# Second graph attention layer: order of the first norms, the weights' low parts and the turns of h1 tiles

**Profile.** How to read it: one execution, slowest core, us unless ns; L and a number is a source line. 1 busy time by engine, 2 the same in 40 slices (tenths; PEclk the granted TensorE clock), 3 DMA queues, 4 the chain that set the end, 5 groups by cost and what they waited for, 6 DMA issues and landing times.

```text
span 1190.3 us, 20787 instructions
## 1 busy us (share of the span) xinstructions
PE 1085.8 (91%) x7873; PEld 910.2 (76%) x7873; DVE 993.9 (84%) x1698; ACT 654.5 (55%) x1070; POOL 145.4 (12%) x155
## 2 busy tenths in 40 slices
PE   6887679988898898799999999999989999999996
PEld 3443556666666666699999899999978888788885
DVE  6988999999999999894884799999797765277864
ACT  6444989999899999422200377676712311232431
POOL 1000000000000000000036021020500025321111
PEclk9999879999999999999999999999989999999998
DMA  3011302020202110653045510204052024245111
GB/s 140 27 62 47 130 2 87 1 88 1 87 5 84 38 55 7 219 176 126 28 142 195 208 43 2 80 1 142 2 177 67 28 78 168 78 147 177 67 64 50
DMA packets 39858, 98.94 MB, mean 83 GB/s; under 512 B 4467, under 2 KB 17147, under 8 KB 39765
## 3 DMA queue, kind: packets, MB, share of 16 engines
q1 hardware_dynamic: 39766, 97.66, 24.1%
HBM read 70.74 MB, written 26.90 MB: 82 GB/s over the span
## 4 chain that ended last, share of the span: by engine, by line
PE 59%; DVE 25%; issue 10%; ACT 3%; DVEq 1%; DMA 1%; POOL 0%; SPq 0%; POOLq 0%; ACTq 0%
PE psum L1005 13%; PE psum L922 13%; PE psum L970 12%; DVE R L1539 12%; PE psum L1033 9%; DVE R L1525 6%; PE psum L701 3%; PE psum L955 3%; PE psum L986 1%; ACT R L1154 1%; PE psum L805 1%; PE psum L1016 1%; ACT R L1170 1%; DVE LC L1503 1%; DVE R L1401 1%
## 5 line engine op out<-in xcount | busy, mean ns | idle before, releaser
L864 PE MATMUL psum<-ident,R 128*128 128x128 f32 (+3 forms) x1200 | 161.0, 284 | 45.1 <-ACT R L1154 44.9
L864 PEld LDWEIGHTS psum<-ident,R 128*128 128x128 f32 (+3 forms) x1200 | 130.7, 144 | 86.8 <-ACT R L1154 74.2
L1539 DVE CUSTOM_DVE_ANT_0 R<-R,LC 128x1250 f32<-128x1250 f32 x120 | 176.0, 1468 | 0.0
L1154 ACT ACTIVATE R<-R,row_max 128x1250 f32<-128x1250 f32 x120 | 161.4, 1345 | 5.2 <-DVE row_max L1539 4.0
L878 PE MATMUL psum<-R 128*64 128x256 f32 (+3 forms) x1200 | 149.5, 388 | 0.0
L1170 ACT COPY R<-psum 128x1280 f32<-128x1280 f32 x120 | 143.3, 1194 | 1.5 <-PE psum L864 1.5
L922 PE MATMUL psum<-w_hi,x1T_hi 128*128 128x256 f32 (+1 forms) x480 | 136.3, 284 | 2.7 <-issue 1.6
L922 PE MATMUL psum<-w_lo,x1T_hi 128*128 128x256 f32 (+1 forms) x480 | 135.0, 281 | 0.0
L922 PE MATMUL psum<-w_hi,x1T_lo 128*128 128x256 f32 (+1 forms) x480 | 134.9, 281 | 0.0
L1525 DVE SCALAR_TENSOR_TENSOR R<-R 128x1250 f32<-128x1250 f32 x80 | 122.5, 1532 | 0.0
L1986 POOL TENSOR_TENSOR rstd<-rstd,minus_half 128x1 f32<-128x1 f32 (+1 forms) x40 | 30.5, 763 | 712.2 <-DVE rstd L1552 712.2
(11 more groups left out here) (223 smaller groups left out, 2569.8 us busy)
## 6 DMA issues: line engine op xcount, KB each, us to landing
R<-rows_spill SPq DMA_DIRECT2D x20, 625.0 KB, 5.2
rowbuf<-rows_spill SPq DMA_DIRECT2D x14, 625.0 KB, 5.3
lc_spill<-LC SPq DMA_DIRECT2D x9, 625.0 KB
LC<-lc_spill SPq DMA_DIRECT2D x9, 625.0 KB, 5.8
res_spill<-colbuf SPq DMA_DIRECT2D x36, 128.0 KB, 2.4
R<-res_spill SPq DMA_DIRECT2D x9, 512.0 KB, 3.4
R<-in_x_dram SPq DMA_DIRECT2D x1, 3456.0 KB
res_spill<-R SPq DMA_DIRECT2D x9, 384.0 KB
```

Of the source, the lines that this page charges most:

```text
L864: last = e.transpose(turn0[r % 2][0:m, s, 0:n_dst], ring[0:n_dst, r % RING0, s * P:s * P + m], ident[0:n_dst, 0:n_dst])
L1154: e.activation(ring[0:m, r % RING0, :], ring[0:m, r % RING0, :], ACT.Exp, bias=row_max[0:m, r % RING:r % RING + 1], scale=-1.0, accum_out= ...
L1539: e.tensor_tensor_reduce(slot, slot, LC[0:m, i, :], 1.0, MIN_CEILING, ALU.add, ALU.min, row_max[0:m, r % RING:r % RING + 1]).then_inc(S.le ...
```

**Starting point.**

| what | before |
|---|---|
| three runs, us | 1192.18, 1194.26, 1196.44 (median 1194.26) |
| profiled execution, its own time | 1192.1 us |
| its span in the profile | 1190.3 us |
| mean granted TensorE clock | 0.976 |
| TensorE matmul busy | 1085.8 us, 91% |
| VectorE busy | 993.9 us, 84% |
| ScalarE busy | 654.5 us, 55% |
| GpSimd busy | 145.4 us, 12% |

**Task.**

```python
h = gat_conv(x, edge_index, W1, a_src1, a_dst1, b1, 4, 256, True)   # softmax over neighbours, 1250 x 1024
h = jax.nn.relu(layer_norm(h, g1, be1))
h = h + (x @ Wr1 + br1)
h1 = h                                                               # 1250 x 1024
h = gat_conv(h, edge_index, W2, a_src2, a_dst2, b2, 1, 768, False)  # begins with h1 @ W2
h = layer_norm(h, g2, be2)
h = h + (h1 @ Wr2 + br2)
```

**Change tried.** In TensorE's program `gemm2` takes the blocks k to be done, waits for W2's low parts block by block in product 0, and no longer waits there for the last unit's output. In products 0 to 8, 15 and 16 the next h1 tile is turned between blocks 0 to 3 and blocks 4 to 7. In VectorE's program the statistics of tile 0 move up by one unit, norm 0 stays in its place, norm 1 and the statistics of tiles 1 and 2 move behind the last unit, and in the rounds of the products each norm is done one tile ahead instead of two. In GpSimd's program the power of tile 0 follows the fourth low part of W2 and that of tile 1 the seventh, and the fifth and sixth low parts wait for two steps of VectorE.

```diff
--- before.py
+++ after.py
@@ -986,25 +986,29 @@
                     last = e.transpose(h1_psum(v)[:, k, 0:m], h_buf[0:m, i, k * P:(k + 1) * P], ident[0:m, 0:m])
                 last.then_inc(S.h1_turned, 1)
 
-            def gemm2(v):
+            def gemm2(v, ks):
                 i = v % NT
                 m = rows[i]
                 his, los = (w2_hi, w2_lo) if v < NT else (wr2_hi, wr2_lo)
-                e.wait_ge(S.h1T_lo, v + 1)
-                if i == 0:
-                    e.wait_ge(S.wr2_lo if v else S.w2_lo, KH)
-                if v < 2:
-                    e.wait_ge(S.h_conv, ROWS1)
-                elif v < NT + 2:
-                    e.wait_ge(S.xl2, v - 1)
-                else:
-                    e.wait_ge(S.base, v - 1 - NT)
-                for k in range(KH):
+                if ks[0] == 0:
+                    e.wait_ge(S.h1T_lo, v + 1)
+                    if v == NT:
+                        e.wait_ge(S.wr2_lo, KH)
+                    if v == 1:
+                        e.wait_ge(S.h_conv, ROWS1)
+                    elif 2 <= v < NT + 2:
+                        e.wait_ge(S.xl2, v - 1)
+                    elif v >= NT + 2:
+                        e.wait_ge(S.base, v - 1 - NT)
+                for k in ks:
+                    if v == 0:
+                        e.wait_ge(S.w2_lo, k + 1)
                     for step, (hs, ws) in enumerate(((h1T_hi, his), (h1T_hi, los), (h1T_lo, his))):
                         for c, w in halves:
                             last = e.matmul(acc2[v % 2][0:m, c:c + w], hs[v % 2][:, k, 0:m], ws[k][:, c:c + w],
                                             start=(k == 0 and step == 0), stop=(k == KH - 1 and step == 2))
-                last.then_inc(S.gemm2, 1)
+                if ks[-1] == KH - 1:
+                    last.then_inc(S.gemm2, 1)
 
             def turn_exp2(r):
                 n_dst = rows[r]
@@ -1049,13 +1053,19 @@
                 else:
                     turn_h1(0)
                 use1(r)
+            turn_amid2 = list(range(NT - 1)) + [NT + 5, NT + 6]
             for v in range(2 * NT):
-                if v + 1 < 2 * NT:
+                if v in turn_amid2:
+                    gemm2(v, range(KH // 2))
                     turn_h1(v + 1)
+                    gemm2(v, range(KH // 2, KH))
                 else:
-                    e.wait_ge(S.h1T_lo, 2 * NT)
-                    turn_exp2(0)
-                gemm2(v)
+                    if v + 1 < 2 * NT:
+                        turn_h1(v + 1)
+                    else:
+                        e.wait_ge(S.h1T_lo, 2 * NT)
+                        turn_exp2(0)
+                    gemm2(v, range(KH))
                 if v == NT + 4:
                     e.wait_ge(S.dots2, 2 * NT)
                     turn_row2(0)
@@ -1907,22 +1917,20 @@
                     elif (r + 1) % 2:
                         recip1(r, 2)
                     rest_exp1(r + 1)
-                if r == ROWS1 - 4:
+                if r == ROWS1 - 5:
                     h_stats(0)
                 if r == ROWS1 - 3:
                     h_norm(0)
-                    h_stats(1)
-                if r == ROWS1 - 2:
-                    h_norm(1)
-                    h_stats(2)
 
 
             for v in range(2 * NT):
                 rest_h1(v)
+                if v == 0:
+                    h_stats(1)
+                if v + 1 < NT:
+                    h_norm(v + 1)
                 if v + 2 < NT:
-                    h_norm(v + 2)
-                if v + 3 < NT:
-                    h_stats(v + 3)
+                    h_stats(v + 2)
                 if v in (6, 7, 8, 9):
                     rest_wr2(2 * (v - 6))
                     rest_wr2(2 * (v - 6) + 1)
@@ -2014,8 +2022,16 @@
             for k in range(KH):
                 e.wait_ge(S.w2_hi, k + 1)
                 e.wait_ge(S.leaky1, min(NT * (H1 - 1) + 7 + k, ROWS1))
+                if k == W2_EARLY:
+                    e.wait_ge(S.least1, ROWS1)
+                if k == W2_EARLY + 1:
+                    e.wait_ge(S.recip1, recips1(ROWS1 - 1) + 2)
                 e.tensor_tensor(w2_lo[k], w2_raw[k], w2_hi[k].bitcast(F32), ALU.subtract).then_inc(S.w2_lo, 1)
-            for i in range(NT):
+                if k == W2_EARLY - 1:
+                    norm_power(NT, 0)
+                if k == KH - 2:
+                    norm_power(NT + 1, 1)
+            for i in range(2, NT):
                 norm_power(NT + i, i)
             e.wait_ge(S.bias2_in, 3 * 16)
             e.tensor_tensor(br2_b, br2_b, be2_b, ALU.add).then_inc(S.bias2, 1)
```

**Predicted.** TensorE was taken to set the end, losing time only where it stands still. Gains of 8.9 us at the seam and 3.3 at two late turns, less 1.8 at product 9, gave 10.4 us: 1184.0 us, range 1180.5 to 1188.5.

**After the run.** The kernel needs nearly the same time, 0.4% less.

| what | before | changed |
|---|---|---|
| median of ten runs each, us | 1194.76 | 1190.24 |
| lowest and highest, us | 1192.18, 1198.41 | 1187.58, 1192.21 |
| ratio | | 0.996, 95% interval 0.9949 to 0.9971 |
| profiled execution, its own time | 1192.1 | 1190.49 |
| its span | 1190.3 | 1188.6 |

The account below looks back on a forecast made before the run.

Parts of the forecast that it names:

- The direction: Whole kernel: faster by over 0.3%, chance 0.92; within 0.3%, 0.05; slower by over 0.3%, 0.03.
- the main cause: Seam between attention units and products: VectorE's 5.77 us wait for tile 0's power goes; product 0 ends 8.9 us sooner.
- The norm of tile 0 starts at once and the last attention product some 7 us sooner, at full clock: At the seam: last attention product starts at about 861.3 instead of 868.56 us and takes some 3.6, not 6.29.
- Product 0 ends 8.9 us sooner: After the seam: product 0 ends near 875.2 instead of 884.1 us, including a pause of about 1 us for tile 1.
- Two turns no longer wait for the row scores: 3.3 us: Late products: waits of 2.2 us at 1013.7 and 0.8 at 1025.6, each with a 0.2 us longer turn, vanish.
- Product 9 waits about 1.8 us, as the attention vectors are loaded only behind norm 9: At product 9: loads land in 4.3 us, VectorE has 1.8 of other work before its dot products; about 1.8 lost.
- The mid-product turns cost nothing otherwise: Inside products: half a product, 4.2 us, covers copy and low part, 3.1 with the turn, so no cost.
- Nothing is lost behind the late turns: End of the products: the forecast had no loss there; it said the other turns should cost nothing.

Follow-up runs that it names:

- the two waits out: Changed kernel with GpSimd's eighth low part of W2 held until norm 1 is done and two dot products moved behind tile 9's low part: 1185.09 us against 1193.88, ratio 0.9915.

**Why the prediction was wrong.**

The direction was right and so was the main cause; the size was not. The forecast was 1184.0 us in a range of 1180.5 to 1188.5, from a gain of 10.4 us; the ten runs gave 1190.24, a gain of 4.5. The trace of the changed kernel is 6.7 us shorter than the one before, from a mark ahead of the change (the start of the product of attention unit 35 of 0 to 39) to the end. So of the 5.9 us that were missing from the gain, the traces place 3.7, step by step below, and 2.2 stay open.

**The main cause of the gain** is the seam between the attention units and the products. Before, VectorE stood still for 5.8 us until GpSimd, busy with the low parts of W2, gave the power of tile 0; TensorE waited 4.9 us, its clock fell to 1.2 GHz, and its last attention product took 6.3 us. With the change the last attention product begins 7.3 us sooner and takes 3.6 us at 2.4 GHz. No part of the change that was tried alone does this. With only GpSimd's part (early powers and the two waits that hold low parts back) the kernel was slower than before, ratio 1.0018 (1.0002 to 1.0033), and product 1 began 1.4 us later. With only the early power of tile 0, the ratio was 0.998 (0.9963 to 0.9997), and product 1 began 2.8 us sooner. With everything but GpSimd's part, the ratio was 0.9993 (0.9973 to 1.0012), and product 1 began 3.5 us sooner. Together it began 7.8 us sooner. (Of the 3.5 and of the 7.8 us, 0.9 is a turn that only moved behind that start.) The early power needs norm 1 and the statistics of tiles 1 and 2 out of the way of the low part of tile 0: with only GpSimd's part TensorE waited 4.9 us for norm 1. And that order needs the power early: with everything but GpSimd's part VectorE waited 6.0 us for it.

Step by step:

- *The norm of tile 0 starts at once and the last attention product some 7 us sooner, at full clock.* Right: 18.4 us behind unit 35's product, against 25.7.
- *Product 0 ends 8.9 us sooner.* This term failed, and it is the largest part of the miss that the traces show. It ended 7.0 us sooner (7.8 at the start of product 1, less the 0.9 of a turn that had only moved). The forecast let every pass of a norm take 1.3 us. But the eighth low part of W2 now falls on norm 1's first pass, which took 2.87 us, and TensorE waited 2.6 us for this norm where a pause of about 1 was in the sum. With the low part held until norm 1 was done, the pass took 1.28 us, the wait was 1.0 us and product 1 began 1.6 us sooner still, 9.4 ahead of before. The profile of before could have warned: VectorE's low part of the second features (two SBUF inputs), 0.95 us by itself, took 2.03 us beside a GpSimd operation, and its dot products of 0.96 us took up to 2.62.
- *Two turns no longer wait for the row scores: 3.3 us.* Nearly: 2.8 us (from a lead of 5.1 at product 10 to 7.9 at product 17). The first pause was taken as 2.2 us from the chain of waits, which counted only four of the eight small row turns ahead of it; the view of waits gave 1.8.
- *Product 9 waits about 1.8 us, as the attention vectors are loaded only behind norm 9.* Right: TensorE waited 1.7 us. With those dot products moved behind the low part of tile 9 the wait was gone. With this wait and the stretched pass of norm 1 both out, the kernel took 1185.09 us against 1193.88, ratio 0.9915 (0.9882 to 0.9947, four runs). That it comes near the forecast of the whole is no support for the sum, which had the product 9 wait in it.
- *The mid-product turns cost nothing otherwise.* Right: the products follow one another every 9.2 us as before.
- *Nothing is lost behind the late turns.* In the profiled execution 1.3 us was lost there, as the row scores' load landed late and TensorE waited 1.7 us for the first exponential. This term was not in the sum at all. It isn't a fixed cost of the change: two other kernels with the same late turns had none of this wait, and a second profile of the kernel before had 1.0 us of it. What the change adds to it on the mean stays open.

So the sum by the trace is 7.0 + 2.8 - 1.9 - 1.3, which is 6.7 us before the terms are rounded, instead of 8.9 + 3.3 - 1.8 = 10.4. (The 1.9 is the wait with 0.1 to 0.2 of small shifts.)

The last 2.2 us between the trace's 6.7 and the timed 4.5 are not explained. The profiled execution of the changed kernel took 1190.49 us, close to the median of 1190.24, while the one of before took 1192.1, 2.7 us under the median of 1194.76; a second one of before took 1193.92. From the mark to the end both of before took the same within 0.5 us. So, as far as these traces show, what is missing does not lie behind the mark but ahead of it, in code that is the same in all kernels: in eight profiled executions unit 35's product began between 842.5 and 849.0 us. An unlucky clock at the seam in the first profile of before was tried as the reason and is wrong, as the second one gave the same stretch within 0.5 us. The other kernels give a hint. The timed gain is short of the traced one by 1.9 us with everything but GpSimd's part (1.5 against 3.4) and by 2.6 us with the two waits out (8.8 against 11.4), which like the whole change have the new TensorE and VectorE programs; it is short by only 0.2 us with the early power alone and by 0.8 us with GpSimd's part alone. That would fit a loss that comes with the new programs. But among the kernels that have them, unit 35's product began at 842.5, 843.1, 847.9 and 849.0 us, one execution each, so whether the changed program is slower there on the mean or only drew so can't be told from these runs.

The Trainium skill, "SBUF — State Buffer", section "SBUF: two separate sides", says that a VectorE operation with two SBUF inputs and a GpSimd operation that reads SBUF contend for a shared port pair: whichever starts first holds it for its whole instruction, while the other stands still. The traces agree: the pass of 1.28 us that began 0.07 us behind a GpSimd operation of 1.86 us took 2.87, while a low part whose first input is PSUM took its usual 1.16 us beside the same kind of GpSimd operation. By that rule, as an estimate with the 1.86 us of the trace, the forecast should have added up to 1.9 us wherever a low part of W2 can start ahead of a norm's pass.

The Trainium skill, "TensorE: Matmul & The Clock Gate", Part 1, says that idle time throttles TensorE to 1.2 GHz and activity releases it. The traces agree as to the fall: the granted clock was 0.50 behind the wait of 4.9 us, and back at 1.00 while TensorE worked on; behind the wait of 2.6 us it was still 1.00.

**What to carry to other kernels.**

When work of two engines is reordered so that it overlaps anew, price each newly overlapping pair at the sum of both durations if they can shut each other out, not at the longer one; here one such pair took 1.6 us of the gain, and in another kernel three passes beside GpSimd's low parts took 7.2 us instead of 3.8. Move a late result forward only together with whatever then stands between it and its user: GpSimd's part of this change alone was slower than none (ratio 1.0018, 1.0002 to 1.0033). And compare two traces from a common mark just ahead of the change, since spans differ by several microseconds in code that nobody touched.

**What the runs showed of the hardware.**

- One pass of 128 x 1024 floats with two SBUF inputs takes VectorE 1.22 to 1.28 us alone, and took 2.72 to 2.87 us where GpSimd's 128 x 768 subtraction of 1.86 us was under way at its start or began with it. The other way round, a power of 128 x 1 values takes GpSimd 0.55 us and took 1.75 to 1.77 us when VectorE was in an operation with two SBUF inputs.
- A pause of the same 4.9 us cost different amounts: the last attention product behind it took 6.29 and 5.89 us in two executions of the kernel before, and 4.63 us in a kernel with the order changed; without a pause it took 3.6. With the pause behind that product, it was the next one, of 48 matmuls, that took 10.86 instead of 8.38 us.
- The load that waits for a store of 384 KB was issued 2.3 us behind that store in most places. At two places near the end of the products it was 4.6 and 3.9 us in one execution and 2.3 us in seven others, and one earlier store, behind the loads of `LC`, took 4.4 to 5.1 us in all eight. The second load of the row scores took 5.8 to 7.4 us. Where a chain of such transfers has no slack, that is a wait in some executions and none in others.
